# Whole loads of K's and Q's weights, h of batch 0 scaled on ScalarE and GpSimd, W tiles one step earlier or later, in a graph attention layer

### What does this kernel compute?

```python
def _rmsnorm(x, alpha, gamma):
    x = x * jax.lax.rsqrt(jnp.mean(x * x, axis=-1, keepdims=True) + 1e-6)
    return alpha * x + gamma
# x (16, 512, 384), adj (16, 512, 512), 8 heads of 48, d_ff 1536, all float32
q, k, v = (split_heads(x @ w + b) for w, b in ((wq, bq), (wk, bk), (wv, bv)))
scores = jnp.einsum('bhqd,bhkd->bhqk', q, k) * 48 ** -0.5 + adj[:, None, :, :]
ctx = jnp.einsum('bhij,bhjd->bhid', jax.nn.softmax(scores, axis=-1), v)   # then heads joined
h = _rmsnorm(x + ctx @ wo + bo, alpha1, gamma1)
y = _rmsnorm(h + jax.nn.silu(h @ w1 + b1) @ w2 + b2, alpha2, gamma2)
return _layernorm(x + y)
```

### What was edited?

`GAMMA_BY_POOL` lists the row tiles (batch, tile) of h whose gamma GpSimd adds, and now has all four of batch 0. VectorE's multiplication of h by rstd and alpha in one instruction becomes one of ScalarE (by rstd) and one of GpSimd (by alpha), one step after the tile's square. W tiles 1 and 3 of batch 0 move from steps 23 and 25 to 22 and 24, and the last square moves two steps ahead. K's and Q's weights are loaded in one transfer each instead of two, with the chunks of x between them, and adj and V's weights behind; of the zero matmuls ahead of the first projection, 5 are taken out and 3 put between K's and Q's first parts.

```diff
-          ... ("W", 0, 0): (21, 21, 21), ("N", 0, 1): (21,), ("W", 1, 0): (23, 23, 23),
-          ("C", 2, 1): (23,), ("W", 2, 0): (23, 23, 23), ("W", 3, 0): (25, 25, 25), ("N", 1, 1): (25,), ("C", 3, 1): (26,),
+          ... ("W", 0, 0): (21, 21, 21), ("N", 0, 1): (21,), ("W", 1, 0): (22, 22, 22),
+          ("C", 2, 1): (23,), ("W", 2, 0): (23, 23, 23), ("W", 3, 0): (24, 24, 24), ("N", 1, 1): (25,), ("C", 3, 1): (26,),
...
-SQUARE_AT = [STEP["W", tt, 0] + (1 if tt < QT - 1 else 2) for tt in range(QT)]
+SQUARE_AT = [STEP["W", tt, 0] + 1 for tt in range(QT)]
...
-GAMMA_BY_POOL = ((0, 0), (0, 1), (0, 2))
+GAMMA_BY_POOL = ((0, 0), (0, 1), (0, 2), (0, 3))
...
+        LOADED_WITH = {3: 0, 4: 1}      # splits 3 and 4: the other columns of wk and wq
...                                      # sync
             load_weight(0)
+            load_x(0, 0)
             load_weight(1)
-            load_x(0)
-            load_weight(3)
-            load_adj_q(0, 0)
-            load_weight(4)
-            load_adj_q(0, 1)
+            load_x(0, 1)
+            load_x(0, 2)
             load_weight(WV)
-            for i in range(2, QT):
+            for i in range(QT):
                 load_adj_q(0, i)
...                                      # gpsimd, step(s)
                     if s == SQUARE_AT[tt] + GAMMA_LAG:
+                        pool.wait_ge(h_scaled, tt + 1)
+                        pool.tensor_tensor(h_rows[:, b, tt, :], h_rows[:, b, tt, :], alpha_b[:], ALU.mult).then_inc(scaled, 1)
                         add_gamma(pool, b, tt)
...                                      # scalar
             split_hi(0)
+            split_x(0, 0)
             split_hi(1)
...
-            for c in range(DC):
+            for c in range(1, DC):
                 split_x(0, c)
...                                      # scalar, step(s)
                         square(0, tt, fill_ps[BANK["W", tt, 0]])
+                    if s == SQUARE_AT[tt] + 1:
+                        act.wait_ge(rstd_ready, tt + 1)
+                        act.activation(h_rows[:, 0, tt, :], h_rows[:, 0, tt, :], ACT.Copy, scale=rstd[:, tt:tt + 1]).then_inc(h_scaled, 1)
...                                      # vector
             split_lo(0)
-            split_lo(1)
             for c in range(DC):
+                if c == 1:
+                    split_lo(1)
                 dve.wait_ge(xT_hi, c + 1)
...                                      # vector, step(s)
-                for tt in range(QT):
-                    if s == SQUARE_AT[tt] + 1:
-                        scale_h(0, tt)
...                                      # tensor
             keep_busy(2)
-            pe.wait_ge(weights_hi[1], w_hi_count(1))
-            keep_busy(4)
-            pe.wait_ge(x_loaded[0][0], 16)
-            keep_busy(1)
...
+                    if (kind, i, b) == ("Q", 0, 0) and 0 in parts:
+                        keep_busy(3)
                     fill(kind, i, b, parts, bank)
```

More of the change, by code:

```diff
@@ L49 @@
 SLOT_COLS = slice(2 * DH, 2 * DH + SLOTS)
-NEAR = SLOT_COLS.stop + 2 * SPARE
 def lent_runs(first, count):
@@ L206, in gnn_layer @@
         moved = [sem(f"moved{b}") for b in range(B)]
+        h_scaled = sem("h_scaled")
         slots_copied, slots_turned, slots_hi, slots_lo = sem("slots_copied"), sem("slots_turned"), sem("slots_hi"), sem("slots_lo")
@@ L248, in split, with split_heads @@
             return [(raw, w.rearrange("(c p) n -> p c n", p=P))], [(raw, hi, lo)], scale
-        def split_heads(w, raw, hi, lo, scale, cols, tiles, slot_at=None):
+        def split_heads(w, raw, hi, lo, scale, tiles, slot_at=None):
             kept = raw[:, :, 2 * DH * (1 + tiles.start):2 * DH * (1 + tiles.stop)] if tiles.start else raw[:, :, 0:2 * DH]
@@ L262, in split_heads @@
                 parts.append((raw[:, :, SLOT_COLS], wvh[:, :, to], wvl[:, :, to]))
-            return [(raw[:, :, cols], w.rearrange("(c p) n -> p c n", p=P)[:, :, cols])], parts, scale
+            return [(raw, w.rearrange("(c p) n -> p c n", p=P))], parts, scale
         def split_wo(raw, hi, lo):
@@ L268, in split_wo @@
             return [(raw[p:p + n, c, :], wo[row:row + n, :]) for c, p, row, n in runs], [(raw, hi, lo)], 1.0
-        FIRST_COLS, OTHER_COLS = slice(0, NEAR), slice(NEAR, D)
-        SPLITS = [split_heads(wk, raw_wk, wkh, wkl, 1.0, FIRST_COLS, slice(0, 1), 0),
-                  split_heads(wq, raw_wq, wqh, wql, SCALE, FIRST_COLS, slice(0, 1), SLOTS),
+        SPLITS = [split_heads(wk, raw_wk, wkh, wkl, 1.0, slice(0, 1), 0),
+                  split_heads(wq, raw_wq, wqh, wql, SCALE, slice(0, 1), SLOTS),
                   split(wv, raw_wv, wvh[:, :, 0:D], wvl[:, :, 0:D], 1.0),
-                  split_heads(wk, raw_wk, wkh, wkl, 1.0, OTHER_COLS, slice(1, TILES)),
-                  split_heads(wq, raw_wq, wqh, wql, SCALE, OTHER_COLS, slice(1, TILES)), split_wo(raw_wo, woh[:], wol[:])]
+                  split_heads(wk, raw_wk, wkh, wkl, 1.0, slice(1, TILES)),
+                  split_heads(wq, raw_wq, wqh, wql, SCALE, slice(1, TILES)), split_wo(raw_wo, woh[:], wol[:])]
         WV, WO = 2, 5
+        LOADED_WITH = {3: 0, 4: 1}
         def chunks(raw):
@@ L378, in load_weight, with load_x @@
                     sp.dma_start(raw, src).then_inc(weights_loaded[i], 16)
-            def load_x(b):
-                for c in range(DC):
-                    sp.dma_start(x_in[:, c, :], xT[b, c * P:(c + 1) * P, :]).then_inc(x_loaded[b][c], 16)
+            def load_x(b, c):
+                sp.dma_start(x_in[:, c, :], xT[b, c * P:(c + 1) * P, :]).then_inc(x_loaded[b][c], 16)
             def load_adj_q(b, i):
@@ L411, in _ @@
             sp.wait_ge(xT_lo, DC)
-            load_x(1)
+            for c in range(DC):
+                load_x(1, c)
             for s in range(FIRST, LAST):
@@ L569, in split_hi @@
                 loads, parts, scale = SPLITS[i]
-                act.wait_ge(weights_loaded[i], 16 * len(loads))
+                act.wait_ge(weights_loaded[LOADED_WITH.get(i, i)], 16 * len(loads))
                 for raw, hi, _ in parts:
```

### What does the profiler show before the change?

How to read it: one execution, slowest core, us unless ns; L and a number is a source line. 1 busy time by engine, 2 the same in 40 slices (tenths; PEclk the granted TensorE clock), 3 DMA queues, 4 the chain that set the end, 5 groups by cost and what they waited for, 6 DMA issues and landing times.

```text
span 256.2 us, 3699 instructions; the slowest of 8 cores (254.2 to 256.2 us)
## 1 busy us (share of the span) xinstructions
PE 244.4 (95%) x1297; PEld 183.7 (72%) x1297; DVE 189.5 (74%) x409; ACT 120.8 (47%) x232; POOL 76.3 (30%) x94
## 2 busy tenths in 40 slices
PE   7999999999999999999789999999999999999990
PEld 7867756665555664565346678899999888899990
DVE  4478697788868989999977499968356677527554
ACT  4454487546374757467497754441011134331111
POOL 3000354701010126043922391017553330067000
PEclk9999999999999999999999999999999999999997
DMA  5999510041332272302215034503300005000100
GB/s 140 268 236 286 129 36 4 8 133 22 93 102 60 82 155 55 96 3 63 61 65 184 0 124 123 156 0 99 88 15 30 33 17 154 0 3 4 57 31 31
DMA packets 14274, 20.79 MB, mean 81 GB/s; under 512 B 1454, under 2 KB 10160, under 8 KB 14256
## 3 DMA queue, kind: packets, MB, share of 16 engines
q1 hardware_dynamic: 13628, 18.39, 25.1%
q0 software_dynamic: 624, 2.17, 3.3%
q10 hardware_dynamic: 4, 0.00, 0.0%
HBM read 17.38 MB, written 1.57 MB: 74 GB/s over the span
## 4 chain that ended last, share of the span: by engine, by line
PE 84%; DVE 10%; issue 2%; ACT 1%; POOL 1%; DVEq 0%; POOLq 0%
PE fill_ps L938 24%; PE score_ps L938 13%; PE fill_ps L1096 12%; PE score_ps L1030 12%; PE ctx_ps L1044 9%; PE ctx_ps L1096 7%; DVE probs L798 3%; PE score_ps L914 3%; DVE score_ps L788 2%; PE fill_ps L1001 1%; PE fill_ps L1007 1%; DVE actl L833 1%; DVE h_rows L751 1%; PE fill_ps L994 1%; DVE h_rows L747 1%
## 5 line engine op out<-in xcount | busy, mean ns | idle before, releaser
L656 ACT ACTIVATE probs<-probs 128x512 f32<-128x512 f32 x64 | 38.5, 630 | 31.9 <-DVE probs L798 31.6
L788 DVE CUSTOM_DVE_ANT_0 score_ps<-score_ps,adj_q 128x512 f32<-128x512 f32 x64 | 42.9, 711 | 10.8 <-PE score_ps L1030 10.6
L798 DVE TENSOR_TENSOR probs<-score_ps,adj_k 128x512 f32<-128x512 f32 x64 | 41.0, 681 | 2.0 <-PE score_ps L1030 1.9
L1044 PE MATMUL ctx_ps<-probs,values 128*64 128x512 f32 x128 | 31.0, 605 | 0.0
L1030 PE MATMUL score_ps<-q_parts,k_parts 49*128 49x512 f32 x192 | 29.1, 407 | 1.5 <-DVE probs L798 1.4
L475 POOL TENSOR_TENSOR values<-values,gamma_b 128x384 f32<-128x384 f32 x8 | 8.1, 1018 | 70.5 <-ACT values L622 70.5
L1030 PEld LDWEIGHTS score_ps<-q_parts,k_parts 49*128 49x128 f32 x192 | 16.7, 185 | 8.2 <-DVE probs L798 5.5
L1096 PE MATMUL fill_ps<-w2h,acth 128*128 128x384 f32 x60 | 20.1, 335 | 0.0
L1096 PE MATMUL fill_ps<-w2h,actl 128*128 128x384 f32 x60 | 20.1, 334 | 0.0
L1096 PE MATMUL fill_ps<-w2l,acth 128*128 128x384 f32 x60 | 20.0, 334 | 0.0
L833 DVE TENSOR_TENSOR actl<-act_f,acth 128x512 fp32r<-128x512 f32 x24 | 18.8, 785 | 0.8
(11 more groups left out here) (166 smaller groups left out, 541.7 us busy)
## 6 DMA issues: line engine op xcount, KB each, us to landing
raw_ff<-in_L_gnn_w_dram SPq DMA_DIRECT2D x12, 384.0 KB, 3.2
adj_q<-in_adj_dram SPq DMA_DIRECT2D x8, 256.0 KB, 5.4
adj_k<-in_adjT_dram SPq DMA_DIRECT2D x8, 256.0 KB, 8.5
x_in<-in_xT_dram SPq DMA_DIRECT2D x6, 256.0 KB, 7.1
x_res<-in_x_dram POOLq DMA_DIRECT2D x2, 768.0 KB, 6.1
x_res<-in_x_dram SPq DMA_DIRECT2D x2, 768.0 KB, 4.6
out_dram<-h_rows SPq DMA_DIRECT2D x8, 192.0 KB, 1.9
k_parts<-k_parts SPq DMA_DIRECT2D x10, 60.0 KB
```

The source lines that it names most:

```text
L656: act.activation(probs[:, slot, h, :], probs[:, slot, h, :], ACT.Exp).then_inc(exp_done, 1)
L788: dve.tensor_tensor_reduce(out=score_ps[u % 2][h][:], in0=score_ps[u % 2][h][:], in1=adj_q[:, i, :], scale=-1.0, scalar=BIG, op0=ALU.add, ...
L798: dve.tensor_tensor(probs[:, x_no % PROB_SLOTS, h, :], score_ps[u % 2][h][:], adj_k[:, i, :], ALU.add)\
L1044: last = pe.matmul(ctx_ps[HALF * h:HALF * (h + 1), :], values[:, b, kc, HEADS[pair][h], :], probs[:, x_no % PROB_SLOTS, h, :], start=(kc = ...
```

### What were the times without the change?

| | |
|---|---|
| time, median of 3 runs | 258.7 us (258.6 to 259.14) |
| the profiled execution's own time | 257.94 us |
| its span, slowest core (core 1) | 256.2 us (the cores: 254.2 to 256.2) |
| busy: PE, PEld, DVE | 244.4, 183.7, 189.5 us |
| busy: ACT, POOL | 120.8, 76.3 us |
| chain of waits that ended last, by engine | PE 84%, DVE 10%, issue 2%, ACT 1%, POOL 1% |

### What was expected?

TensorE was taken to set the pace at both places, losing time to VectorE in batch 1's attention. 258.7 - 1.7 (attention) - 0.3 (start) = 256.7 us; predicted 256.8 us, range 255.4 to 258.5 us.

### Faster or slower?

Change in run time: +0.76%.

The changed kernel takes 261.02 us (259.91 to 261.13, 4 runs) against 258.72 us: 1.0076 of before, with a 95% interval of 1.0047 to 1.0106. The two medians are 2.3 us apart; the ratio compares the means of the runs, which are 2.0 us apart. It is slower, where 2 us less were forecast. The profiled execution took 261.05 us; its slowest core is core 2 with a span of 259.3 us, and the cores spread from 255.0 to 259.3 us where they spread from 254.2 to 256.2 us before.

The account below looks back on a forecast made before the run.

Parts of the forecast that it names:

- attention part: Batch 1's attention: taking VectorE's scalings away and spreading the W tiles over four steps gains 1.7 us.
- The landing of Q's weights: At the start: Q's whole weights and what stands ahead, at some 257 GB/s, land near 8 us.
- Q's second matmul: At the start: waits until about 10.2 us, for ScalarE's split and VectorE's 0.88 us for the low part.
- The gain of the zero matmuls: At the start: two zero matmuls less would be 0.9 us; 0.3 us left because Q's second matmul waits.
- TensorE's 2.78 us idle: Batch 1's attention: TensorE's waits for row maximum, probs and last tile of h, all it can win there.
- the first gap: Batch 1's attention: TensorE idles 1.56 us for the row maximum behind VectorE's scalings; most of it should go.
- the last one: Batch 1's attention: TensorE idles 0.25 us for the last tile of h; most of it should go.
- the second: Batch 1's attention: TensorE idles 0.97 us more for probs; part of it should go.
- The GpSimd rival: Steps 22 to 28: GpSimd delivers h's last tile late, attention held up 2 us; 259.4 us with later weights; slower 0.09.
- Nothing gives it back: On the way to the end: neither gain is lost again, as TensorE leads the chain of waits nearly throughout.

### Why was the prediction wrong?

**What set the time.** The whole loads of K's and Q's weights. They bring Q's first weights to ScalarE at 10.1 us instead of 5.1 us, in the mean of the cores, and the first K tile 2.8 us later. With only the loads put back in two parts, all else changed, the kernel took 0.9915 of before, and with the loads whole 1.0076. With only the start of the change, whole loads among it, it took 1.0164, and with only its attention part 0.9922.

**The landing of Q's weights, the step that failed.** I added up the bytes up to the end of Q's weights (1.44 MB), divided by some 257 GB/s and got 8 us. They landed at 8.6 to 11.2 us, 10.1 us in the mean. Q's second matmul, which I had put at about 10.2 us, started at 10.4 to 13.1 us, 11.9 us in the mean. The rate was not what failed. Core 2 of the changed kernel, the slowest:

```profile
2.00:4.00 2.00, 2.00 (x11) 2.00 (x11) 0.00 (x0) 0.81 (x1) 0.94 (x2) 1.00 0.79 148
4.00:6.00 2.00, 1.10 (x6) 0.80 (x4) 0.62 (x3) 0.00 (x0) 0.00 (x0) 1.00 0.92 236
6.00:8.00 2.00, 1.16 (x9) 1.17 (x10) 0.69 (x6) 0.24 (x1) 0.00 (x0) 1.00 0.96 281
8.00:10.00 2.00, 1.64 (x6) 1.06 (x5) 1.48 (x8) 1.00 (x4) 0.00 (x0) 1.00 1.06 240
10.00:12.00 2.00, 2.00 (x8) 1.69 (x7) 0.10 (x1) 0.74 (x6) 0.00 (x0) 1.00 0.91 265
```

The last number of each row is GB/s. By 8.0 us this core had moved 0.3 + 0.5 + 0.6 MB, nearly the 1.44 MB, as forecast. What failed is the step from bytes moved to a transfer complete. By 6.0 us the core had moved 0.8 MB, more than K's 0.59 MB that stand first in the queue, and K's weights were there only at 7.7 us; Q's were there at 11.2 us, when some 2.2 MB had moved. Transfers queued behind move while the first is unfinished, and a transfer is there when its last part is. The Trainium skill says in "DMA: Bandwidth & Descriptors", section "Queues, rings and completion order", that a copy is split over up to 16 rings, and completion is not first in, first out. The trace agrees so far as the bytes of later transfers moved ahead of the first one's last part; K's and Q's weights themselves still landed in their order, and it does not show which part came last.

**The clock, left out.** I priced the start as if every matmul went at the rate of before. TensorE idled 1.74 us for the bias rows (the small bias load landed at 5.3 us instead of 3.4 us, among the larger ones) and 0.36 us for x, and the matmuls then stood 0.43 us apart until 16.6 us on the slowest core, 0.23 us at full rate. With seven more zero matmuls and the same loads none of the 15 projection matmuls behind the first three ran at half rate (27 of 120 on the eight cores with the changed kernel), the first K tile was read at 14.8 us in the mean instead of 15.3 us, and the ratio was 1.0031 instead of 1.0076 (the intervals overlap). By the slow matmuls the clock costs 0.7 us in the mean of the cores and 1.8 us on the slowest one. The page "TensorE: Matmul & The Clock Gate" of the Trainium skill, section "What's actually happening", has the clock follow how busy the array has been; the granted clock in these profiles agrees, it fell behind a stretch with 0.61 of 2.00 us busy and one with 1.92 of 4.00 us, though other cores kept it behind like stretches.

**The mean and the maximum.** The metric takes the slowest core. The cores now leave the start 4.3 us apart (13.2 to 17.5 us), before 1.9 us. I summed for one core.

**The gain of the zero matmuls, 0.9 us cut to 0.3 us.** It did not come at all: even with the loads in two parts the first K tile is read at 12.8 us, against 12.5 us before. The first projection matmul did start 2.0 us earlier there (6.4 us instead of 8.4 us in the mean), but Q's weights, now behind a chunk of x, were split at 7.8 us instead of 5.1 us.

**The attention part, right in kind, half in size.** VectorE's scalings did hold the row maximum up, and with them gone the steps 21 to 29 are 0.9 us shorter, not 1.7 us. Of TensorE's 2.78 us idle 1.79 us remained, at the next units' row maximum and probs; I had counted on most of the first gap and the last one, and part of the second. The GpSimd rival did not happen: its last addition to h ended in time, and steps 29 to 31 took 4.6 us as before. What I missed is the second worth of this part: it fills the gap at which the clock may fall. With the start of the change alone the clock fell there on 6 of 8 cores and cost them 1.1 to 2.5 us, and by the mean granted clocks it probably did so in 6 of the 7 executions of the kernel before beside which the attention part alone was timed. The kernel with the attention part alone gained 0.8%, 2.0 us. That this is near the 1.7 us of the forecast is luck: 0.9 us of it come by the forecast's way, and most of the rest probably by the clock.

**Nothing gives it back.** This held, in both directions: from the first K tile on, all stages kept their length to 0.02 us up to step 21, so that each microsecond of the start was on the final time.

### What carries over to other kernels?

The first operands should be as small as the first matmuls allow: 198 KB were there 2.6 to 3.7 us after the issue, 576 KB took 3.9 to 7.4 us, and the order in the queue did not protect them from the transfers behind. Price a load by a landing of like size in a trace (bytes over a rate told when the bytes had moved, not when a transfer was complete), take the latest core's, and count the matmuls that run at half clock behind each wait. A change made of two parts is best timed in parts: here one won 0.8% and the other lost 1.6%. Compare the granted clocks of every core in every timed run, and not only the profiled one: a gap that cost one core nothing cost another 2.5 us in the same execution.

### What did the runs show that was not expected?

With whole loads, in all four kernels that had them (32 cores), exactly one core of each pair 0 and 1, 2 and 3, 4 and 5, 6 and 7 got K's weights late: one of the pair began to split them at 4.6 to 5.7 us, the other at 7.1 to 8.2 us, and which one changed from run to run. With the 198 KB loads all cores had them at 3.4 to 4.4 us (32 cores). The Trainium skill, "HBM Reference", section "Specifications (TRN2)", has the two cores of a pair share one memory's bandwidth; the pairing fits that, but no run here had one core of a pair idle, so the cause is not shown. In all 16 pairs with large first loads one core was late, and the slowest core sets the time.

The other surprise is the clock's fall in the middle of the attention: with the start of the change alone a like gap cost one core 2.5 us and another nothing.
